# Moving softplus, step sizes and bias rows from the end of a stage to the head of the next, with one scan state in each of steps 1 to 16

## The diff under test

The softplus (ScalarE, two activations of 128x2048), the step sizes (`deltas`, VectorE, eight operations of 128x512) and the adding of the output bias to `hid` (GpSimd, four operations of 128x512) are taken from the end of a stage and emitted at the head of the stage after it. `deltas` stands behind the rotary work of step 0. The raw softplus argument then lives in another place of the region, except in the first preparation, which keeps its own softplus and step sizes. As the step sizes come later, no scan unit stands in step 0 any more; states 0 to 15 stand in steps 1 to 16, two units each, where before two units stood in each of steps 0 to 17 but for one unit in steps 7, 8, 11 and 12.

```diff
-ONE_UNIT = (7, 8, 11, 12)
-SCAN_BESIDE, _n = [], 0
-for _s in range(STEPS - 1):
-    _k = 1 if _s in ONE_UNIT else 2
-    SCAN_BESIDE.append(list(range(_n, _n + _k)))
-    _n += _k
+SCAN_BESIDE = [[]] + [list(range(NU * _s, NU * (_s + 1))) for _s in range(DS)]
+_n = NUNIT
...
-        spa, _ = carve(qst0 + HPC * S, [EC, S])
+        spa_alone, _ = carve(qst0 + HPC * S, [EC, S])
+        spa_later, _ = carve(at_hm, [EC, S])
...
+            spa = spa_alone if alone else spa_later
...
@@ ScalarE, head of the attention @@
                         if scan_beside:
                             load_b(0)
                             load_c(0)
+                            softplus()
+                            act.wait_ge(s_["delta_done"], EC)
...
@@ ScalarE, end of a stage @@
                         inv_root(lnh, STATS_TWICE, 2)
-                        softplus()
                         last_features_hi()
...
                             steps_raw(2)
                             steps_raw(3)
-                            softplus()
...
@@ GpSimd, head of the attention @@
                     if attend:
+                        add_bias(hid, D)
                         for s in range(STEPS):
-                            inputs(scans[s])
+                            if s:
+                                inputs(scans[s])
                             for w in range(2 if s < H2 else 0):
...
+                            if s == 0:
+                                if scan_beside:
+                                    pool.wait_ge(s_["du_done"], EC)
+                                inputs(scans[s])
...
@@ GpSimd, end of a stage @@
                     features_lo(h1f, 1 if attend else 0)
-                    add_bias(hid, D, ROWS_HID)
...
@@ VectorE, head of the attention @@
                             for w in range(2 if s < H2 else 0):
                                 rope_in(s, w)
+                            if s == 0 and scan_beside:
+                                deltas()
...
@@ VectorE, end of a stage @@
                     last_features_lo(h1f, 1 if attend else 0)
-                    if front is not None:
-                        deltas()
```

More of the change, by code:

```diff
@@ L1172, in softplus @@
                     def softplus():
-                        act.wait_ge(*own.now())
+                        if own.n:
+                            act.wait_ge(*own.now())
                         nc.scalar.activation(spa, spa, ACT.Exp, scale=-1.0).then_inc(*own.one())
@@ L1579, in chunk_lo, with add_bias @@
                                                     pair[:, m % NPAIR, 0, c], ALU.subtract).then_inc(s_["ch_lo"], 1)
-                    def add_bias(dst, o, rows):
-                        if rows:
-                            pool.wait_ge(s_["ln_rows"], rows)
+                    def add_bias(dst, o):
                         for t in range(T):
@@ L1680, in _ @@
                             inputs(scans[k])
-                    add_bias(xt, 0, ROWS_X)
+                    if joined:
+                        pool.wait_ge(s_["ln_rows"], ROWS_X)
+                    add_bias(xt, 0)
                     for j in range(JCOLS + NCOLS):
@@ L1865, in add_out @@
                             dve.wait_ge(s_["a_free"], a_pos["wo", g - 1, t] + 1)
+                        else:
+                            dve.wait_ge(s_["bias_in"], t + 1)
                         src = full_a()
@@ L2121, in _ @@
                             conv(e)
-                    dve.wait_ge(s_["bias_in"], T)
+                    dve.wait_ge(s_["bias_in"], 2 * T if attend else T)
                     for t in range(T):
```

## The computation

```python
x = x + attn1(layernorm(x))                 # 32 heads of 16, 8 key groups
x = x + ssm(ctx, z=layernorm(x))            # selective scan: 512 channels, 16 states
x = x + ffn(layernorm(x))                   # h = hidden + attn2 (16 heads of 128, rotary, causal); h + MoE of 4, top 2

def ssm(hidden, z):
    u = silu(conv(in_proj(hidden)))         # depends on ctx alone
    dt_lo, Bm, Cm = split(x_proj(u))
    delta = softplus(dt_proj(dt_lo) + b)    # the "step sizes"
    # 16 states n: state[n] = state[n] * exp(delta * A[n]) + (delta * u) * B[n];  y += state[n] * C[n]
    return (y + D * u) * silu(z)
```

## Where the time went without the edit

| | |
|---|---|
| time, median of 3 | 2800.01 us |
| time of the profiled execution | 2797.71 us |
| its span | 2795.9 us |
| PE busy | 2257.2 us (81%) |
| DVE busy | 1867.0 us (67%) |
| ACT busy | 1301.7 us (47%) |
| POOL busy | 1220.0 us (44%) |
| mean granted TensorE clock | 0.886 of full speed |

### Its profile

One profiled execution on the slowest core, in us unless ns is written; L12 is line 12 of the kernel. 1 busy time (PEld: TensorE's weight loads), 2 busy tenths in 40 slices (PEclk: granted clock), 3 DMA queues, 4 the chain that ended last, 5 costly groups with the idle time before them and its releaser, 6 DMA issues. The chain is left out here.

```text
span 2795.9 us, 28366 instructions
## 1 busy us (share of the span) xinstructions
PE 2257.2 (81%) x9928; PEld 1007.7 (36%) x9928; DVE 1867.0 (67%) x2565; ACT 1301.7 (47%) x2221; POOL 1220.0 (44%) x596
## 2 busy tenths in 40 slices
PE   3566665789978888789978888689978898799989
PEld 1221112345533223345434223344444222355544
DVE  5678876798874655798884663798894672644431
ACT  5445554455542454454443354455553355244431
POOL 2677862896642011696563011397671201211121
PEclk7777777999988999899988999799988899899989
DMA  5675512322214112232215012222215002121111
GB/s 195 182 224 186 192 43 80 119 70 84 91 51 83 43 30 67 102 100 72 82 45 115 32 20 80 84 94 83 81 67 109 37 13 57 69 91 61 61 57 60
DMA packets 74365, 238.47 MB, mean 85 GB/s; under 512 B 10912, under 2 KB 27808, under 8 KB 55024
## 3 DMA queue, kind: packets, MB, share of 16 engines
q1 hardware_dynamic: 48880, 152.76, 18.0%
q10 hardware_dynamic: 25344, 83.90, 9.3%
HBM read 190.35 MB, written 41.68 MB: 83 GB/s over the span
## 5 line engine op out<-in xcount | busy, mean ns | idle before, releaser
L2108 DVE TENSOR_REDUCE nm<-PS 128x1 f32<-128x512 f32 x512 | 333.2, 682 | 206.8 <-PE PS L1012 205.4
L1607 POOL TENSOR_TENSOR ys<-ys,region 128x1024 f32<-128x1024 f32 x128 | 346.5, 2707 | 150.4 <-DVE region L1821 150.4
L416 PE MATMUL PS<-ht,pair 128*128 128x512 bf16 x768 | 303.7, 395 | 120.6 <-PEq L433 56.1
L1618 POOL TENSOR_TENSOR region<-region 128x1024 f32<-128x1024 f32 x128 | 366.4, 2864 | 70.9 <-DMA region<-xd_d 54.1
L1497 ACT ACTIVATE region<-PS 128x1024 f32<-128x1024 f32 x256 | 258.2, 1022 | 240.1 <-PE PS L1023 235.2
L1817 DVE TENSOR_TENSOR_SCAN region<-region 128x1024 f32<-128x1024 f32 x96 | 329.7, 3434 | 13.7 <-ACT region L1248 10.9
L1658 POOL TENSOR_TENSOR region<-region 128x512 f32<-128x512 f32 x128 | 203.0, 1595 | 249.1 <-DVE region L1843 244.0
L417 PE MATMUL PS<-ht,pair 128*128 128x512 bf16 x768 | 303.2, 395 | 0.0
L418 PE MATMUL PS<-ht,pair 128*128 128x512 bf16 x768 | 302.5, 394 | 0.0
L1012 PE MATMUL PS<-region 96*128 96x512 bf16 x512 | 216.3, 430 | 83.6 <-DVE nm L2108 81.1
L1023 PE MATMUL PS<-region 99*128 99x512 bf16 x512 | 206.7, 425 | 38.7 <-ACT region L1497 36.9
(11 more groups left out here) (225 smaller groups left out, 4199.7 us busy)
## 6 DMA issues: line engine op xcount, KB each, us to landing
pair<-pair_d SPq DMA_DIRECT2D x96, 1024.0 KB, 5.2
region<-xd_d ACTq DMA_DIRECT2D x128, 256.0 KB, 3.4
pair<-chunks ACTq DMA_DIRECT2D x24, 1024.0 KB, 7.5
pair_d<-pair ACTq DMA_DIRECT2D x24, 1024.0 KB, 4.8
region<-stk_d SPq DMA_DIRECT2D x120, 128.0 KB, 5.8
stk_d<-region SPq DMA_DIRECT2D x20, 384.0 KB, 3.0
xt<-x SPq DMA_DIRECT2D x4, 1024.0 KB, 6.1
x_d<-xt SPq DMA_DIRECT2D x4, 1024.0 KB, 4.4
```

What stands on the lines that cost most here:

```text
L416: nc.tensor.matmul(dst, l(0), r(0), start=start, stop=False)
L1607: nc.gpsimd.tensor_tensor(y, y, mem.bx[:, i % 2], ALU.add).then_inc(s_["y_acc"], 1)
L1618: nc.gpsimd.tensor_tensor(mem.bx[:, i % 2], mem.du[:, NE * u:NE * (u + 1)], mem.bb[:, s % 2].unsqueeze(1).to_broadcast([P, NE, S]), ALU.mu ...
L2108: nc.vector.tensor_reduce(nm1[:, c % 2, i:i + 1], src, AX.X, ALU.max, negate=True).then_inc(*Af.one())
```

## Expected

It took VectorE, packed through most steps of an attention with a scan, and the serial stage end as bounds; 33 + 13 + 24 - 18 = 52 us off 2800.0 gave 2748 us, 8 times in 10 between 2728 and 2772.

## Timing with the edit

The kernel now needs 2.9% less time.

The changed kernel takes 2718.01 us (median of 4 runs, 2716.2 to 2720.59) against 2799.56 us for the kernel before (4 runs): a ratio of 0.9709, 95% interval 0.9692 to 0.9726, or 81.5 us less. The prediction had the direction right; its time was 2748 us and its range began at 2728, so the result lies outside.

What follows compares the result with a forecast made beforehand.

Steps and rivals of the forecast that it cites:

- Stage ends: End of each stage: ends 9.5 us earlier at three boundaries and 4.8 us at one, 33 us won.
- Tails: Step 17 to next row block's statistics: losing two units wins 8 of 11 us, 24 us in all.
- Heads: Next stage's head: step sizes replace two scan units, step 1 begins 4.5 us earlier, 13 us over three stages.
- Middle: Steps 7, 8, 11 and 12: a second unit lengthens each by about 1.5 us, 18 us dearer over three stages.
- The other side: Twelve steps pay 5.6 us each, heads and tails bound by TensorE and ScalarE: about 2834 us; chance of slower 0.03.

## Review

### Why the prediction was right in direction and wrong in size

**Main cause of the outcome.** The kernel became 81.5 us faster because work was taken out of three places where VectorE or GpSimd alone held up the rest, and put where TensorE or nothing was waiting for it. By the two traces the stage ends (from the last features of a stage to the first rotary work of the next) gave 32.5 us, the step 0 of the three attentions with a scan 14.2, the tails of these attentions (from step 15, the last with a new head, to the statistics of the next row block) 22.8, and steps 1 and 2 another 5.7. The receiving steps charged nothing (steps 3 to 14 took 3.3 us less). Of the two halves the new distribution of the units is the greater: alone it took the kernel to 2739.7 us, 59.9 us faster, while the moves of softplus, step sizes and bias rows alone gave 2788.0 us, 11.6 us. Together they give 10 us more than the sum of the two, mainly because with units left in step 0 the moved step sizes stand ahead of them, and step 0 then takes 22.6 us instead of 15.6: step 0 alone accounts for 11.3 us between the sum and the whole.

TensorE's granted clock is higher in the changed kernel (0.898 against 0.886 in the mean), but it is not where most of the time went. In one stage it is 0.98 in steps 3 to 14 of both kernels. In the tail it rose from 0.84 to 0.90, but there VectorE was busy for 41.3 of 42.6 us in the kernel before, so it was VectorE that held the tail. How much of the tails' 22.8 us the clock gave was not separated.

**Stage ends: right.** The prediction counted 9.5 us at three boundaries and 4.8 at the fourth, 33 us in all, from the ends of each engine's last work; measured 32.5. It gave both GpSimd's and VectorE's ends as bare time; putting only the bias rows back at the end cost 17.9 us.

**Tails: right.** It counted 8 of the 11 us of two units in step 17, 24 us over three stages, as the last head's chain would appear behind them. Measured 22.8, and 24.2 with the units moved alone; in one tail VectorE now waits 3.29 us for TensorE and 0.88 us for ScalarE, and these waits are that chain.

**Heads: right for step 0, short for step 1.** It let step 1 begin 4.5 us earlier, 13 us in all; measured 14.2. It missed what happens to the scans of step 1. The first state now stands there, where GpSimd has no earlier products to add up yet: in one stage the two scans take 3.16 and 2.26 us where in the kernel before they took 4.13 and 3.17, and step 1 falls from 16.0 to 14.1 us, 5.7 us over three stages. This is read from the two traces; no run tested it by itself. With the new distribution of units but the step sizes left at the stage end, the four scans of steps 1 and 2 shrank too (11.5 us against 14.6), but the two steps together did not get shorter (0.4 us): there step 0 takes only 7.7 us and VectorE waits for TensorE instead.

**Middle: the step that failed.** The prediction charged 1.5 us to each of the steps 7, 8, 11 and 12 for its second unit, 18 us in all. Measured: 3.3 us less for steps 3 to 14, so this term was off by 21 of the 30 us that the whole forecast was short. With the four units of each stage left out again the kernel took 2713.0 us for 2718.0, and steps 3 to 14 took no less (611.8 against 610.8 us). The growth of the four steps themselves was not far off: in one stage they grew by 8.0 us together, 2.0 each. The step that failed is the overlap: that growth was added to the time of the whole stretch, as if VectorE held every step there, while TensorE, busy for 133 of 140 us, held the stretch, and other steps shrank by nearly as much. Two things in the estimate went wrong.

- The free time was read from steps 11 and 12 alone (3.5 and 2.8 us). But TensorE was busy for 133 of the 140 us of steps 7 to 14, and VectorE, ahead after its light steps, paid in waits all along: in one stage 22.0 us of waits in steps 7 to 14 of the kernel before, and 11.2 us in the changed one. The longest steps of the kernel before, 9 and 13 with 20.8 us each, held 4.2 us of such waits apiece and fell to 16.2 and 16.6 us, while steps 7, 8, 10 and 12 grew by 3.1, 1.4, 1.8 and 3.9 us. With the four units left out, steps 9 and 13 took 20.8 us again. Looking only at the steps that the diff names, the prediction saw the growing ones and not the shrinking ones.
- The unit was priced at up to 5.6 us, with a scan of 4.42 us. In that stage the 12 scans of steps 7 to 14 took 41.4 us in the kernel before (3.45 us each); the 16 of the changed kernel took 48.3 us (3.02 each). So four more scans cost VectorE 6.9 us, 1.7 each, and with their products (1.22 us each) 11.8 us, nearly what the vanished 10.8 us of waits held.

**The other side.** A slower kernel at 2834 us needed added units that hide nowhere and heads and tails bound by TensorE and ScalarE. Neither happened: the units hid wholly, and the tails shortened by 7.6 us a stage before that chain took over.

### What to carry to other kernels

Where every engine must be through before the next stage may start, look at what each engine does after the last result that the next stage needs: all of it is bare time until every such engine is relieved, and here relieving only one of the two (VectorE and with it ScalarE, with GpSimd's work left at the end) gave 13.7 of 32.5 us. When work is spread over a pipeline of steps, find the busiest engine over the whole stretch and not in one step. In this kernel making some steps lighter for another engine was worth nothing, as its waits only came back in the neighbours, and the work cost less there than at the two ends. Two moves that share a place must be priced together: here the first step had to be emptied of scan units for the move of the step sizes to pay.

### What the runs showed of the hardware

The same scan takes between 2.26 and 4.47 us in these traces, depending on what GpSimd does at that moment. Two scans of one step of the kernel before, VectorE's timeline and then GpSimd's:

```profile
1945.43 2.28 DVE L1817 TENSOR_TENSOR_SCAN region<-region 128x1024 f32<-128x1024 f32 x1
...
1951.91 4.13 DVE L1817 TENSOR_TENSOR_SCAN region<-region 128x1024 f32<-128x1024 f32 x1
```

```profile
1941.67 1.27 POOL L1658 TENSOR_TENSOR region<-region 128x512 f32<-128x512 f32 x1 [0.56 <-issue]
1949.05 2.35 POOL L1607 TENSOR_TENSOR ys<-ys,region 128x1024 f32<-128x1024 f32 x1 [6.11 <-DVE region L1821]
1951.54 2.35 POOL L1618 TENSOR_TENSOR region<-region 128x1024 f32<-128x1024 f32 x1
```

The first scan runs while GpSimd is idle (from 1942.94 to 1949.05). The second is issued at 1951.91, 0.37 us after a GpSimd operation that lasts until 1953.89; 2.28 us after that end would be 1956.17, and the scan ends at 1956.04. It behaves as if it had waited for GpSimd's operation and then run at its own pace. The same sum (the end of the GpSimd operation that is running when the scan is issued, or else the scan's own start, and then 2.28 us) gives the end of all 96 of these scans to within 0.14 us, in the kernel before and in the changed one. The Trainium skill ("SBUF — State Buffer", sections "Who interferes with whom" and "Summary: rules for kernel authors") says that VectorE and GpSimd hold a shared pair of ports one at a time for a whole instruction, also when the VectorE operation has two SBUF inputs and the GpSimd operation reads SBUF, and that the later one waits until the first is done. These times agree with it, and so do GpSimd's: of its 128 rotary sums most took 1.25 to 1.28 us, while 21 in the kernel before and 32 in the changed one took 3.2 to 3.3 us, each of them issued while VectorE had a scan. No experiment took GpSimd's work away by itself, so the reading rests on such pairs in the traces.

The consequence was not expected: what a unit of work costs VectorE is not a constant. Four more scans in steps 7 to 14 cost it 1.7 us each net, and moving units changed the busy time of 96 unchanged scans by 23.7 us. The time was not saved outright: GpSimd's rotary sums took 22.5 us more, so the waiting went from VectorE to GpSimd. It cost TensorE nothing that the pages show: its wait for these sums did not grow (22.9 us by the page of the changed kernel, 30.3 us before).
